# Delta recurrence with the sequence index innermost, and its eight-element sums as three additions

### What does this kernel compute?

```python
def out_step(M, xs):                       # M: 8 x 8 state of a head
    qt, kt, vt = xs
    yt = jnp.einsum('bhnde,bhne->bhnd', M, qt)
    Mk = jnp.einsum('bhnde,bhne->bhnd', M, kt)
    kouter = kt[..., None, :]
    M = M - alpha * (Mk[..., None] * kouter) + beta * (vt[..., None] * kouter)
    return (M, yt)
```

### Which lines change?

All tensors of the recurrence that had (sequence b, element e) as last axes get (e, b). The matmuls that sum over e then read runs of 16 neighbouring floats where they read every eighth float; ScalarE's copies write runs of 16 where they wrote every eighth float. On VectorE each half's slices are runs of 8 floats, and the one `tensor_reduce` over e becomes three `tensor_tensor` additions of 128, 64 and 32 elements per partition, the first two in place. So a sub-step has 9 instructions per half in place of 7.

```diff
--- before.py
+++ after.py
@@ -1394,14 +1394,14 @@
             yview = yT[:, :].rearrange("p (b n t) -> p t n b", b=B, t=SUB)
 
             XQ, XW, XK = range(3)
-            kwq = sbt("kwq", [P, 2, 3, SUB, NS, B, DH])
-            mkq = sbt("mkq", [P, 2, (NS + 1) * SUB, B, DH])
+            kwq = sbt("kwq", [P, 2, 3, SUB, NS, DH, B])
+            mkq = sbt("mkq", [P, 2, (NS + 1) * SUB, DH, B])
             ub = sbt("ub", [P, 2, SUB, NS, B])
-            state = sbt("state", [P, 2, B, DH])
+            state = sbt("state", [P, 2, DH, B])
             dot = sbt("dot", [P, 2, SUB, HB])
-            outer = sbt("outer", [P, 2, SUB, HB, DH])
-            pair = sbt("pair", [P, 2, 2, HB, DH])
-            near = sbt("near", [P, 2, HB, DH])
+            outer = sbt("outer", [P, 2, SUB, DH, HB])
+            pair = sbt("pair", [P, 2, 2, DH, HB])
+            near = sbt("near", [P, 2, DH, HB])
             corr = sbt("corr", [P, 2, NP, HC])
             (r_full, spread_in, blk_done, corr_ready, ys_full, ys_read, chain, p_full, added) = (
                 sem(n) for n in "r_full spread_in blk_done corr_ready ys_full ys_read chain3 p_full added".split())
@@ -1440,7 +1440,7 @@
                         pe.wait_ge(corr_ready, n + 1)
                         if not known(n, 0):
                             pe.wait_ge(ys_read, n)
-                        rows = mkq[:, par, 0:NS * SUB].rearrange("p (n t) b e -> p e t n b", n=NS)
+                        rows = mkq[:, par, 0:NS * SUB].rearrange("p (n t) e b -> p e t n b", n=NS)
                         for e in range(DH):
                             pe.matmul(bank[4][:, 0:NBT], ident, rows[:, e], start=(e == 0), stop=False,
                                       skip_group_check=True)
@@ -1487,10 +1487,10 @@
                             if later and m == 8:
                                 act.wait_ge(blk_done, n - 1)
                             act.wait_ge(r_full, n * FILLS + (m + 1))
-                            to = kwq[:, k, PLACE[m // 4]].rearrange("p t n b e -> p (t n b) e")
+                            to = kwq[:, k, PLACE[m // 4]].rearrange("p t n e b -> p e (t n) b")
                             e = 2 * (m % 4)
-                            act.activation(to[:, :, e:e + 2].rearrange("p n e -> p e n"),
-                                           bank[RING[m % EARLY]][:, :].rearrange("p (e n) -> p e n", e=2),
+                            act.activation(to[:, e:e + 2],
+                                           bank[RING[m % EARLY]][:, :].rearrange("p (e m b) -> p e m b", e=2, b=B),
                                            ACT.Identity).then_inc(spread_in, 1)
 
                     def store_y(n, c, k):
@@ -1514,7 +1514,7 @@
                 def _(dve):
                     v = Tally(dve, chain)
                     v.step(dve.memset(state[:, 0, :, :], 0.0))
-                    PER = NS * 7 * 2 - 1
+                    PER = NS * 9 * 2 - 1
 
                     def corrections(c, par, k):
                         h = half(hq, c, k)
@@ -1534,47 +1534,49 @@
                             dve.wait_ge(ys_full, n - 1)
                         ready = [v.value(), None]
                         for k in range(NS):
-                            for op in range(7 if not (last and k == NS - 1) else 3):
+                            for op in range(9 if not (last and k == NS - 1) else 5):
                                 for part in range(2):
                                     bs = slice(part * HB, (part + 1) * HB)
-                                    now = state[:, k % 2, bs, :]
+                                    now = state[:, k % 2, :, bs]
                                     u = ub[:, par, :, k, bs]
-                                    nxt = state[:, (k + 1) % 2, bs, :]
+                                    rows = mkq[:, par, (k + 1) * SUB:(k + 2) * SUB, :, bs]
+                                    nxt = state[:, (k + 1) % 2, :, bs]
                                     if ready[part] is not None:
                                         dve.wait_ge(chain, ready[part])
                                     elif part == 1 and not first:
                                         dve.wait_ge(blk_done, n)
                                     if op == 0:
                                         ins = dve.tensor_tensor(
-                                            mkq[:, par, k * SUB:(k + 2) * SUB, bs, :],
-                                            now.unsqueeze(1).broadcast_to((P, 2 * SUB, HB, DH)),
-                                            kwq[:, par, XQ:XW + 1, :, k, bs, :].rearrange("p x t b e -> p (x t) b e"),
+                                            mkq[:, par, k * SUB:(k + 2) * SUB, :, bs],
+                                            now.unsqueeze(1).broadcast_to((P, 2 * SUB, DH, HB)),
+                                            kwq[:, par, XQ:XW + 1, :, k, :, bs].rearrange("p x t e b -> p (x t) e b"),
                                             ALU.mult)
-                                    elif op == 1:
-                                        ins = dve.tensor_reduce(dot[:, part],
-                                                                mkq[:, par, (k + 1) * SUB:(k + 2) * SUB, bs, :], AX.X,
-                                                                ALU.add)
-                                    elif op == 2:
+                                    elif op < 3:
+                                        w = rows[:, :, 0:DH >> op]
+                                        ins = dve.tensor_tensor(w, w, rows[:, :, DH >> op:2 * DH >> op], ALU.add)
+                                    elif op == 3:
+                                        ins = dve.tensor_tensor(dot[:, part], rows[:, :, 0], rows[:, :, 1], ALU.add)
+                                    elif op == 4:
                                         ins = dve.tensor_tensor(u, dot[:, part], u0[:, :, k, bs], ALU.add)
-                                    elif op == 3:
+                                    elif op == 5:
                                         if k == 0 and part == 0:
                                             dve.wait_ge(spread_in, n * FILLS + 12)
                                         ins = dve.tensor_tensor(
-                                            outer[:, part], kwq[:, par, XK, :, k, bs, :],
-                                            u.unsqueeze(3).broadcast_to((P, SUB, HB, DH)), ALU.mult)
-                                    elif op == 4:
+                                            outer[:, part], kwq[:, par, XK, :, k, :, bs],
+                                            u.unsqueeze(2).broadcast_to((P, SUB, DH, HB)), ALU.mult)
+                                    elif op == 6:
                                         ins = dve.tensor_tensor(pair[:, part], outer[:, part, 0:2], outer[:, part, 2:4],
                                                                 ALU.add)
-                                    elif op == 5:
+                                    elif op == 7:
                                         ins = dve.tensor_tensor(near[:, part], now, pair[:, part, 0], ALU.add)
                                     else:
                                         ins = dve.tensor_tensor(nxt, near[:, part], pair[:, part, 1], ALU.add)
-                                    if k == NS - 1 and op == 6 and part == 1:
+                                    if k == NS - 1 and op == 8 and part == 1:
                                         ins.then_inc(blk_done, 1)
                                     else:
                                         v.done(ins)
                                         ready[part] = v.value()
-                                if k == NS - 1 and op == 2:
+                                if k == NS - 1 and op == 4:
                                     dve.wait_ge(chain, v.value())
                                     corrections(c, par, par)
```

### What did one profiled run look like?

How to read it: one execution, slowest core, us unless ns; L and a number is a source line. 1 busy time by engine, 2 the same in 40 slices (tenths; PEclk the granted TensorE clock), 3 DMA queues, 4 the chain that set the end, 5 groups by cost and what they waited for, 6 DMA issues and landing times. The chain is left out here.

```text
span 1496.0 us, 24310 instructions
## 1 busy us (share of the span) xinstructions
PE 1242.7 (83%) x7003; PEld 886.3 (59%) x7003; DVE 1090.8 (73%) x2812; ACT 881.3 (59%) x1493; POOL 119.2 (8%) x253
## 2 busy tenths in 40 slices
PE   3888888888874799999999988969999999714686
PEld 2455555555563578777787763347777777512465
DVE  6666666666539677777777773869988888696996
ACT  3555555555443689888998875657666666212342
POOL 0000101010004100000000000000000000001662
PEclk9999999999955699999999997989999999955888
DMA  5000000000000111111111100000000000000000
GB/s 182 1 2 0 0 0 0 0 0 0 1 1 0 39 50 42 42 43 47 42 48 43 42 22 0 1 1 1 1 0 0 0 0 0 0 15 1 7 21 28
DMA packets 21852, 27.12 MB, mean 18 GB/s; under 512 B 1665, under 2 KB 11378, under 8 KB 21810
## 3 DMA queue, kind: packets, MB, share of 16 engines
q1 hardware_dynamic: 21810, 26.61, 5.9%
HBM read 24.37 MB, written 2.23 MB: 18 GB/s over the span
## 5 line engine op out<-in xcount | busy, mean ns | idle before, releaser
L1075 DVE TENSOR_TENSOR ffn_hl<-ffnw_w1n,ffn_hh 128x512 fp32r<-128x512 f32 x256 | 171.9, 690 | 96.9 <-ACT ffn_hh L1057 91.5
L601 ACT ACTIVATE att_prob<-bank 128x384 f32<-128x384 f32 x256 | 111.6, 488 | 166.8 <-PE bank L427 166.8
L1051 ACT ACTIVATE ffnw_w1n<-bank,ffn_b1T 128x512 f32<-128x512 f32 x256 | 176.4, 689 | 28.3 <-PE bank L1017 17.3
L1492 ACT ACTIVATE delta_kwq<-bank 128x512 f32<-128x512 f32 x192 | 182.4, 1154 | 14.0 <-PE bank L1435 14.0
L676 DVE TENSOR_REDUCE att_mx<-bank 128x3 f32<-128x384 f32 x256 | 130.1, 551 | 68.4 <-PE bank L413 68.4
L1057 ACT ACTIVATE ffn_hh<-ffnw_w1n 128x512 fp32r<-128x512 f32 x256 | 162.0, 633 | 8.1
L1445 PE MATMUL bank<-delta_mkq,const 128*128 128x256 f32 x256 | 120.9, 640 | 5.5 <-DVE delta_corr L1523 5.5
L1435 PE MATMUL bank<-delta_kq,delta_sel 128*128 (+1 forms) x512 | 116.2, 381 | 0.0
L1015 PE MATMUL bank<-ffn_xh,ffn_w1h 128*128 (+1 forms) x256 | 103.0, 403 | 2.2 <-DVE ffnw_w2n L1116 2.2
L1435 PEld LDWEIGHTS bank<-delta_kq,delta_sel 128*128 128x128 f32 x512 | 96.2, 190 | 12.5
L1017 PE MATMUL bank<-ffn_xl,ffn_w1h 128*128 (+1 forms) x256 | 102.1, 399 | 0.0
(11 more groups left out here) (234 smaller groups left out, 2634.9 us busy)
## 6 DMA issues: line engine op xcount, KB each, us to landing
ffnw_w2n<-gates SPq DMA_DIRECT2D x64, 256.0 KB, 3.1
x<-in_L_attn_x SPq DMA_DIRECT2D x4, 512.0 KB, 5.6
ffnw_w2n<-in_L_ffn_w SPq DMA_DIRECT2D x1, 2048.0 KB
out_x<-x SPq DMA_DIRECT2D x8, 256.0 KB, 2.2
const<-in_const SPq DMA_DIRECT2D x1, 400.0 KB
fp_wdn<-in_L_ffn_w_down SPq DMA_DIRECT2D x1, 176.0 KB, 2.4
gates<-ffn_gT SPq DMA_DIRECT2D x8, 16.0 KB
fp_wgn<-in_L_ffn_w_gate SPq DMA_DIRECT2D x2, 64.0 KB, 1.9
```

What stands on the lines that cost most here:

```text
L601: act.activation(prob[:, g % 2, r, :], bank[A_BANK + r][:, 0:3 * P], ACT.Exp).then_inc(p_ready, 1)
L1051: act.activation(hid[:, n % 4, :], bank[n % 4][:, :], ACT.Gelu_apprx_tanh, bias=b1T[:, n:n + 1]).then_inc(hid_ready, 1)
L1075: dve.tensor_tensor(hl[:, n % 4, :], hid[:, n % 4, :], hh[:, n % 4, :].bitcast(F32), ALU.subtract).then_inc(hl_ready, 1)
L1492: act.activation(to[:, :, e:e + 2].rearrange("p n e -> p e n"), bank[RING[m % EARLY]][:, :].rearrange("p (e n) -> p e n", e=2), ACT.Identi ...
```

### How long did it take before?

| quantity | value |
|---|---|
| time, median of 3 runs | 1490.48 us (1490.4 to 1490.9) |
| the profiled execution: its time, its span | 1497.75 us, 1496.0 us |
| first L1548 to the end of the last L1523 | 1006.32 to 1291.28 us |
| one block in the middle, start of L1448 to start of L1448 | 1105.04 to 1123.55 us: 18.51 us |
| the second block on VectorE, L1523 to L1523 | 1021.30 to 1036.90 us: 15.60 us |
| 1110 to 1150 us: busy TensorE, VectorE, ScalarE | 40.00, 33.60, 26.99 us of 40 |
| granted clock of TensorE there | 1.00 (2.4 GHz) |
| last run of L1445 | 1291.34 us, 7.75 us, after a wait of 5.47 us for L1523 |

### What was predicted before the run?

TensorE bounds the middle at 18.51 us a block before, VectorE at about 17.4 us after. Terms of -14.3, +3.3, -3.9 and about -1 us make together -16 us, so about 1474 us, range 1465 to 1485.

### Faster or slower?

New time over old: 1.0141, so slower.

The kernel after takes 1514.42 us (median of 4) against 1490.69 us before: a ratio of 1.0141 (95% interval 1.0118 to 1.0164), 1.4% slower. The forecast was 1474 us. The profiled execution before lies some 7 us above its median, so the spans of the two traces differ by 18.3 us only.

The account below looks back on a forecast made before the run.

Parts of the forecast that it names:

- TensorE sets the pace before, and its sums over e speed up to the rate of the spreading: Middle of the recurrence: TensorE busy all 18.51 us a block; faster sums save 3.9 us, leaving about 14.6 us.
- VectorE's sub-step grows by 0.28 us, since each half waits for its own chain: VectorE in the recurrence: 411 ns reduction becomes additions of 691 ns, 0.28 us more a sub-step, 1.1 us a block.
- So a block takes 17.4 us: Recurrence: VectorE, 16.28 us a block without waits, gains 1.1 us and takes over as the limit at about 17.4 us.
- 13 blocks at TensorE's pace gain 1.1 us each, the first two and the last lose as much: Blocks of the recurrence: 13 at the old TensorE pace give -14.3 us; three already at VectorE's pace give +3.3 us.
- The first copies before VectorE can start save about 1 us: Start of the recurrence: ScalarE's first copies, which VectorE must await, shorten, about -1 us.
- The last sum over e becomes 3.9 us shorter: End of the recurrence: TensorE's last sum over e stands alone there, so its whole saving counts, -3.9 us.
- The rival named, additions as dear as the reduction, 1510 us: VectorE: each addition costs 411 ns, a block 19.6 us, about 24 us more against 5 saved; near 1510 us; slower 0.07.

### Why was the prediction wrong?

The change was forecast to save 16 us, because VectorE's instructions would take over the pace at 17.4 us a block from TensorE's 18.51; it cost 24 us.

With the same arithmetic written out without a loop the kernel took 1470.75 us in place of 1514.42, and no such wait was left. With four blocks in a turn there were two waits in place of five, and 1495.47 us. With the three additions on the old order of the axes, and nothing else changed, the waits were there too: 1516.78 us. The new order of the axes with one reduction, so with the shorter loop, had none: 1487.83 us. The packets on the instruction queue go with the waits: 48 in both kernels with additions in a loop of two blocks, 39 with four blocks in a turn, 29 written out, 22 in both kernels with the reduction.

The Trainium skill's page "Runtime: NRT & Kernel Launch", section "Instruction fetch mechanics", says that a taken branch whose target is no longer in the small window of loaded instructions forces a fetch before execution goes on. The traces agree: two packets of 8 KB, 2.6 us apart, lie in a stop of 5.42 us, one before and one behind the first three register instructions of the body.

Step by step:

- *TensorE sets the pace before, and its sums over e speed up to the rate of the spreading.* Right: at full clock 16 instructions take 3.72 us in place of 7.54, 0.233 us each against 0.225 for the spreading. The Trainium skill, page "SBUF — State Buffer", section "Door 1: The DMA port swizzle", says that each access that crosses to a new 16-byte line pays a penalty. TensorE's reads agree: every eighth float, each on a new line, 0.471 us an instruction, neighbours 0.233.
- *VectorE's sub-step grows by 0.28 us, since each half waits for its own chain.* Right for the instructions themselves: written out, a block takes 16.61 us against 15.60 for the second block before, 0.25 us more a sub-step.
- *So a block takes 17.4 us.* This is the step that failed. It took VectorE's block as its old time plus the added durations, 16.28 + 1.1 us, and put the loading of the loop's code at nothing. In the loop a block takes 18.05 us without the fetch (1120.85 to 1138.90), 0.65 us more than forecast, and the fetch brings it to 20.75. Over the loop's 12 blocks that is 26.5 us of waits at the starts of turns and 7.8 us of slower blocks, some 34 of the 40 us by which the forecast missed. Against the written-out kernel a block in the loop takes 1.44 us more beside the fetch, 12 x 1.44 = 17.3 us; with the 26.5 us of waits that accounts for the 43.7 us between the two. About half of the 1.44 us existed before, 16.28 against 15.60 us a block, but lay under TensorE's time. Of the 1.44 us, 0.3 us are two short stops in every turn, 0.26 and 0.38 us; the rest are starts that come later: a sub-step takes 4.16 us in the loop and 3.95 written out.
- *13 blocks at TensorE's pace gain 1.1 us each, the first two and the last lose as much.* The count was off by a little: of the 15 steps from corrections to corrections before the change, the first four take 15.60, 16.49, 16.33 and 17.65 us, the other eleven, the last among them, 18.1 to 18.5. All 15 at 17.4 us would have saved 8.3 us, not 11.
- *The first copies before VectorE can start save about 1 us.* Right: from ScalarE's first copy to VectorE's first instruction it is 8.07 us in place of 9.11.
- *The last sum over e becomes 3.9 us shorter.* Two thirds right: 7.75 us became 5.13. The forecast took both at the full clock of the middle, but after the idle time at the end TensorE has less: a mean granted clock of 0.61 before and 0.71 after, so for a part of the sum 1.2 GHz (in the written-out kernel 0.56, and the last sum took 6.40 us). The old sum hardly felt it, 7.75 us against 7.54 at 1.00; the new one did, 5.13 against 3.72.
- *The rival named, additions as dear as the reduction, 1510 us:* near the time, wrong in its cause; the additions took 285, 219 and 188 ns.

What remains open: whether the length of a turn alone decides that it is loaded again, or also where in the instruction stream it begins. The added instructions changed both, and moving the loop without changing it was not tried. Why the loop's other 1.4 us a block arise (the register instruction ahead of each wait is the likely reason) was argued, not isolated.

### What carries over to other kernels?

Count instructions, not only their durations, when a change sits in a loop of many short ones: here 16 more a block cost 26 us in branches back and hid a gain that the same arithmetic without the loop shows (1470.75 us). Where an engine stops at the first instruction of a loop's body, turn after turn, look whether the releaser that the profile names belongs to that block at all, and look at the instruction queue in the same microseconds. An engine that was idle before hides its own overheads; price them before making it the bottleneck.

### What did the runs show of the hardware?

- A branch back in VectorE's loop stopped it for 5.0 to 5.5 us with turns of 322 recorded instructions or 642, and for at most 0.5 us with 258 (the new order with one reduction); the same blocks written out ran without a stop.
- Writing every eighth float doubled ScalarE's copy: 1154 ns for 512 elements, 605 in runs of 16.
- VectorE's reduction over elements 16 floats apart took 576 ns, over neighbours 411. Of its three additions two did not care, 285 and 219 to 220 ns on either order of the axes; the one that reads every eighth float in the old order took 210 ns there and 188 in the new.
- TensorE's sums over every eighth float took 7.54 us at a granted clock of 1.00 and 7.75 at a mean of 0.61; over runs of 16 floats 3.72 us at 1.00 and 5.13 at 0.71.
